# Row maxima sent one step earlier, query projections four steps later, in a one-core decoder layer

### What is the reference?

```python
def bitnet_linear(x, weight, scale_param):
    s = jnp.maximum(jnp.mean(jnp.abs(weight), axis=1), 1e-08)
    binary_w = jnp.sign(weight / s[:, None])
    y = jnp.einsum('bsi,oi->bso', x, binary_w)
    return y * (s * scale_param)[None, None, :]
...
k = jnp.repeat(k, N_REP, axis=1)
v = jnp.repeat(v, N_REP, axis=1)
scores = jnp.einsum('bhqd,bhkd->bhqk', q, k) / np.sqrt(HEAD_DIM)
attn = jax.nn.softmax(scores, axis=-1)
out = jnp.einsum('bhqk,bhkd->bhqd', attn, v)
return bitnet_linear(out, o_weight, o_scale)
...
x = x + _L0_attn_ref(_layernorm(x, axis=-1), ...)
x = x + _L0_xattn_ref(_layernorm(x, axis=-1), ctx_4096, ...)
x = x + _L0_ffn_ref(_layernorm(x, axis=-1), ...)
```

### What was edited?

`top` moves from the sixth to the fifth step of each unit. Half of the fourth projection of a group moves from ahead of the tile loop into its steps 0 to 3, and the projections behind it come four steps later each. Loads, norms and transposes of the next group come four steps later too, and its first three projections run from step 44 at one chunk a step, eight chunks to seven steps. In the first group the weight preparation is laid into other steps.

```diff
-    order += flip_sign(3) + key(0, 1) + top(0) + signs(4) + [("wload", OB)]
+    order += flip_sign(3) + key(0, 1) + top(0) + signs(4)
...
-    for part in q_parts(0, 3):
+    for part in q_parts(0, 3)[:4]:
         order += part
-    order += flip_sign(4)
...
-        for tq in range(4, KB):
+        for tq in range(3, KB):
             for c, part in enumerate(q_parts(g, tq)):
-                put((tq - 4) * UH + c, *part)
+                if tq > 3 or c > 3:
+                    put((tq - 3) * UH + c - 4, *part)
         if g == 0:
-            for tq, at in ((5, 1), (6, 9), (7, 17)):
+            put(2, *flip_sign(4))
+            put(1, ("wload", OB))
+            for tq, at in ((5, 5), (6, 13), (7, 21)):
                 put(at, *signs(tq))
                 put(at + 4, *flip_sign(tq))
                 if tq < 7:
-                    put(at + 1, ("wload", tq + 1))
-            for i, at in enumerate((3, 13, 21, 41, 44, 48, 52, 56)):
+                    put(at, ("wload", tq + 1))
+            for i, at in enumerate((9, 17, 25, 43, 46, 50, 54, 58)):
...
-            for i, at in ((1, 6), (2, 14), (3, 36), (4, 38), (5, 42), (6, 46), (7, 49)):
+            for i, at in ((1, 10), (2, 18), (3, 39), (4, 41), (5, 45), (6, 48), (7, 52)):
                 put(at, ("wload", OB + i))
         if g + 1 < NG:
             for m in range(3):
-                put(24 + m, ("load", "x", g + 1, m))
-                put(28 + m, ("norm", "x", g + 1, m))
-            put(33, ("load", "x", g + 1, 3))
-            put(36, ("norm", "x", g + 1, 3))
+                put(28 + m, ("load", "x", g + 1, m))
+                put(32 + m, ("norm", "x", g + 1, m))
+            put(37, ("load", "x", g + 1, 3))
+            put(40, ("norm", "x", g + 1, 3))
             for m in range(TILES):
                 for h in range(2):
-                    put(32 + 2 * m + h, *turn("x", g + 1, m, h))
+                    put(36 + 2 * m + h, *turn("x", g + 1, m, h))
             for tq in range(3):
                 for c, part in enumerate(q_parts(g + 1, tq)):
-                    put(40 + tq * UH + c, *part)
+                    put(min(44 + tq * 7 + c * 7 // 8, GROUP_HEADS - 1), *part)
...
-            if i % UH == 5 and i // UH + 1 < KV_HEADS:
+            if i % UH == 4 and i // UH + 1 < KV_HEADS:
                 step += top(g * KV_HEADS + i // UH + 1)
...
-            order += stream[6] + stream[7] + [("o_load", g, 3)]
-            for part in q_parts(n, 3):
-                order += part
+            order += stream[6] + q_parts(n, 3)[0] + q_parts(n, 3)[1] + stream[7] + [("o_load", g, 3)]
+            order += q_parts(n, 3)[2] + q_parts(n, 3)[3]
```

### What did one profiled run look like?

How to read it: one execution, slowest core, us unless ns; L and a number is a source line. 1 busy time by engine, 2 the same in 40 slices (tenths; PEclk the granted TensorE clock), 3 DMA queues, 4 the chain that set the end, 5 groups by cost and what they waited for, 6 DMA issues and landing times.

```text
span 1596.8 us, 22580 instructions
## 1 busy us (share of the span) xinstructions
PE 1409.5 (88%) x8423; PEld 989.6 (62%) x8423; DVE 936.7 (59%) x1643; ACT 707.6 (44%) x1584; POOL 483.1 (30%) x434
## 2 busy tenths in 40 slices
PE   5877899789978998687888989887899999999998
PEld 3545455545554555345766767675788888888886
DVE  5477555755565456454857758466374573673645
ACT  5164603441344124402765747475454444453442
POOL 2045402551254225611212112113252242252331
PEclk9998999899988998988999999998899999999999
DMA  5865454626451644136554636345610220220111
GB/s 185 115 117 128 94 84 97 114 41 114 99 108 29 113 107 61 41 139 178 145 146 106 176 90 171 93 106 155 234 55 1 78 81 1 79 80 0 67 66 53
DMA packets 94880, 157.54 MB, mean 99 GB/s; under 512 B 9910, under 2 KB 49076, under 8 KB 94772
## 3 DMA queue, kind: packets, MB, share of 16 engines
q1 hardware_dynamic: 94772, 156.11, 39.2%
HBM read 82.15 MB, written 25.17 MB: 67 GB/s over the span
## 4 chain that ended last, share of the span: by engine, by line
PE 67%; DVE 12%; DMA 8%; ACT 5%; issue 4%; SPq 3%; POOL 1%; DVEq 0%; ACTq 0%; POOLq 0%
PE bank L935 15%; PE bank L947 7%; PE bank L861 7%; PE bank L742 6%; PE bank L776 4%; DMA q_stack<-top_rows 3%; PE bank L920 3%; PE bank L696 3%; PE bank L756 3%; PE bank L875 3%; PE bank L789 2%; PE bank L819 2%; PE bank L960 2%; PE bank L846 2%; PE bank L802 2%
## 5 line engine op out<-in xcount | busy, mean ns | idle before, releaser
L1465 POOL TENSOR_TENSOR fold<-wide 128x512 f32<-128x512 f32 x128 | 163.0, 1274 | 321.0 <-ACT wide L1015 235.7
L1268 DVE TENSOR_REDUCE neg_top<-bank 128x2 f32<-128x512 f32 x256 | 171.3, 684 | 88.3 <-PE bank L756 87.6
L1015 ACT ACTIVATE wide<-bank 128x512 f32<-128x512 f32 x256 | 150.8, 596 | 146.7 <-PE bank L776 142.7
L776 PE MATMUL bank<-q_stack,k_stack 98*128 98x512 f32 x256 | 144.5, 567 | 61.3 <-DMA q_stack<-top_rows 59.9
L1537 POOL TENSOR_TENSOR v_lo<-v_all,v_hi 128x512 fp32r<-128x512 f32 x88 | 122.7, 1396 | 247.4 <-ACT v_hi L1100 247.4
L935 PE MATMUL bank<-pT_hi,v_hi 128*128 128x512 f32 x352 | 137.3, 390 | 2.6 <-POOL v_lo L1537 2.6
L935 PE MATMUL bank<-pT_hi,v_lo 128*128 128x512 f32 x352 | 137.1, 390 | 0.0
L935 PE MATMUL bank<-pT_lo,v_hi 128*128 128x512 f32 x352 | 137.0, 389 | 0.0
L1422 DVE SCALAR_TENSOR_TENSOR inner<-bank,b_cols,inner 128x512 f32<-128x512 f32 x88 | 66.0, 750 | 112.6 <-PE bank L935 109.3
L1032 ACT ACTIVATE wide<-bank,neg_max 128x256 f32<-128x256 f32 x256 | 120.0, 489 | 8.3 <-DVE neg_max L1298 8.3
L776 PEld LDWEIGHTS bank<-q_stack,k_stack 98*128 98x128 f32 x256 | 51.4, 202 | 106.5 <-DMA q_stack<-top_rows 71.2
(11 more groups left out here) (176 smaller groups left out, 3106.5 us busy)
## 6 DMA issues: line engine op xcount, KB each, us to landing
q_stack<-hi_lo SPq DMA_DIRECT2D x96, 256.0 KB, 5.6
xin<-x_scratch SPq DMA_DIRECT2D x33, 512.0 KB, 4.5
xq_stack<-xhi_lo SPq DMA_DIRECT2D x128, 128.0 KB, 2.4
x_res<-in_x SPq DMA_DIRECT2D x19, 512.0 KB, 4.6
x_scratch<-x_res SPq DMA_DIRECT2D x16, 512.0 KB, 2.7
xin<-in_ctx SPq DMA_DIRECT2D x16, 512.0 KB, 4.6
x_group<-x_scratch SPq DMA_DIRECT2D x32, 256.0 KB, 3.5
x_scratch<-x_group SPq DMA_DIRECT2D x32, 256.0 KB, 2.6
```

Of the source, the lines that this page charges most:

```text
L776: pe.matmul(tiles[m % 2][:, :], kst[0:SUB + 2, tq, b * SEQ + kt * P:b * SEQ + (kt + 1) * P], qst[U % Q_STACKS][0:SUB + 2, 2 * hp:2 * hp + ...
L1015: act.activation(PT[m % PT_RING][:, :], tiles[m % 2][:, :], ACT.Exp).then_inc(sem["tile_exped"], 1)
L1268: dve.tensor_reduce(neg_top[U % 2][:, r, b, :], tops[n % 2][:, :].rearrange("p (a b) -> p a b", a=QT), AX.X, ALU.max, negate=True).then_in ...
L1465: pool.tensor_tensor(fold[f % FOLD_RING][:, :], PT[2 * f % PT_RING][:, :], PT[(2 * f + 1) % PT_RING][:, :], ALU.add).then_inc(sem["folded" ...
```

### What were the times without the change?

| | us |
|---|---|
| median of three runs | 1609.73 |
| the profiled execution | 1598.57 |
| its span | 1596.8 |
| TensorE busy | 1409.5 (88%) |
| VectorE busy | 936.7 (59%) |
| ScalarE busy | 707.6 (44%) |
| the tile matmuls (L776), busy | 144.5 |
| idle before them | 61.3 |
| `q_stack<-hi_lo`, 96 copies of 256 KB, median issue to landing | 5.6 |

### What happened to the run time?

New time over old: 1.0111, so slower.

| | before | after |
|---|---|---|
| median, us | 1606.34 | 1627.23 |
| lowest to highest | 1598.57 to 1616.58 | 1621.6 to 1629.15 |
| span of the profiled execution | 1596.8 | 1623.3 |
| busy, TensorE | 1409.5 | 1422.0 |

The ratio is 1.0111, 95% interval 1.0079 to 1.0143: the change costs 1.1%, some 18 us. The medians of the table alone would give 1.3% (1627.23 / 1606.34); the ratio rests on more executions, 21 of the kernel after with a median of 1625.23 us. The prediction said 1647 us. The median before is not the 1609.73 us of the first three executions, as a fourth, 1602.94 us, has joined them.

A forecast was written before the change was run, and what follows sets the result against it. The prediction took TensorE to set the time, stopping only for maxima not landed before a unit's first tile. 50 us added less 12 us gained gave +38 on 1609.7, so 1647 us, range 1582 to 1692.

The forecast's parts named there:

- That the maxima would be ready sooner but land later: Before a unit's first tile: low half ready some 2.5 us sooner, copies landing at 441.6, 3.1 us later than 438.50.
- That 16 units lose 3.1 us each, 50 us in all: Units whose maxima's copies follow 768 KB of projection copies: 16 x 3.1 = 50 us added.
- the one place of that kind in the trace before: k_stack's copies at 64.75, followed at once by copies of maxima, which landed 6.6 to 7.0 us after issue.
- That four units wait some 6 us behind input loads and stay as they are: Four of the twenty units with copies in front already wait about 6 us behind input loads and should not change.
- That five units gain 12 us: About five units without copies in front lose their 2.3 us stop before the first tile, 12 us in all.
- the sum: 50 us added, 12 us gained: +38 us on 1609.7, predicted 1647 us.
- That moved PE work counts as nothing: The projection chunks that move are the same PE work in another place, counted as nothing.
- The other side, 1555 us if small copies are not held behind large ones: The 60 us of stops go, little replaces them, about 1555 us; chance of faster by over 1%: 0.24.

### Why the direction was right and the size too large

**The main cause.** The change is two parts that work against each other. Sending the row maxima one step earlier, alone, made the kernel 2.8% faster (1559.99 us against 1602.49). The four-step shift of the projections and of what goes with them, alone, made it 3.6% slower (1662.75 us); both together, 1.1% slower (1627.23 against 1606.34). So the shift costs 62 us on top of the earlier maxima (1.0111 - 0.9723 = 0.0388 of 1604). The part that makes the change a loss is the order of two groups of copies: the shift lets each projection's three 256 KB copies start just before the two 8 KB copies of the maxima for which TensorE stops, and these then landed 5.9 to 6.1 us after issue instead of 1.8. With only those issues swapped on SyncE, TensorE's stops before a unit's first tile (a unit is eight steps of the loop, and its first tile needs the maxima) fell from 55.3 to 4.0 us and the kernel took 1599.0 us, 0.9966 of the kernel before and no longer slower. That is 23 of the 62 us (1.0111 - 0.9966 = 0.0145); input loads that came four steps later are 11 more, and 28 are left open below.

**That the maxima would be ready sooner but land later: right.** In the unit compared, VectorE wrote the low half 2.6 us sooner, counted from the unit's first tile (7.9 us behind it instead of 10.6; 2.5 was forecast), and the next unit's first tile still stood 3.09 us instead of 2.26.

**That 16 units lose 3.1 us each, 50 us in all: the step that failed, by its size.** Over the same four groups, the sixteen units meant (those that end at the first tile of the second, third, fourth and sixth unit) grew by 17.8 us together, read from the starts of their first tiles. First, the unit was timed too late: from its first tile to the issue of the maxima the prediction had 9.6 us (425.2 to 434.8), the trace after has 8.4 (438.3 to 446.7), and the unit grew by 1.8 us, not 3.1. The landing was right: the second of the two copies landed 6.6 us after the first was issued, where 6.8 was forecast. That closeness is partly luck, as the 6.8 us came from the one place of that kind in the trace before, where older copies were still in flight too. Second, the four waits for the second unit's first tile cost nothing: in three groups the first unit also holds output projections and is long enough for the maxima to land in either kernel (22.8 and 23.1 us), and in the first group it went from 14.5 to 13.8 us. Third, the units before the sixth unit's first tile did not grow on average (-3.3, +1.0, -1.0 and +3.0 us). The loss is in the eight before the third and the fourth unit, 17.8 us.

**That four units wait some 6 us behind input loads and stay as they are: the wait was misread, and one unit was wrong.** Three had such stops (5.23, 5.25 and 6.00 us), but at two of them both copies landed 1.8 us after issue, and at the third one took 2.9 and the other 1.8. VectorE wrote the low half 5.2 to 6.8 us after the transpose, as norms of input tiles and the softmax finish lay between; in the third it also waited 1.5 us for a load just before. The stop of the second group in the kernel before:

```profile
303.37 0.28 PE L765 MATMUL bank<-ident,neg_top 128*16 128x128 f32 x1
...
308.57 0.27 DVE L1275 TENSOR_TENSOR top_rows<-bank,top_rows 16x128 fp32r<-16x128 f32 x1
...
310.74 0.79 PE L776 MATMUL bank<-q_stack,k_stack 98*128 98x512 f32 x1 [5.25 <-DMA q_stack<-top_rows]
```

With the maxima one step earlier and nothing else changed, these three stops fell to 0.3 us or less. The last group loads nothing ahead, its unit waited 2.51 us and grew from 13.4 to 17.5 us; the four grew by 3.9 us together.

**That five units gain 12 us: the stops went, most of the time did not.** The stops of 0.65, 1.66, 2.29 and 2.67 us before the seventh unit's first tile went, and the one before the eighth in the last group fell from 3.03 to 0.54 us, 9.7 us in all. The five units became shorter by only 2.0 us together; what fills them instead was not isolated. The other three eighth units stood at nothing in the sum. There the first query projection of the next group now ends two steps before the maxima, its copies are issued 0.7 to 1.3 us ahead of theirs, and the stops grew from 2.2 to between 3.06 and 3.47 us, the units by 4.8 us.

**That moved PE work counts as nothing: not shown right.** The sum had no term for the transpose of the maxima, which takes the bank given back one step before and waited 11.6 us for it in all. All units of the tile loop together grew by 24.4 us (about 17.8 + 3.9 - 2.0 + 4.8), against the +38 us of the sum. The direction was right for the reason given, from a sum whose largest term was near three times too large.

**The clock.** TensorE was busy 12.5 us longer with the same matmuls in the profiled execution, but this is not shown to be a cost of the change: over many executions the median of its granted clock was 0.955 in the kernel after and 0.952 in the kernel before, and with the stops gone the busy time was still 1420.7 us instead of 1422.0. In the shift alone, where the stops before tiles are 34.0 us longer, the granted clock did fall, to 0.940, and TensorE was busy 25.3 us longer.

**The other side, 1555 us if small copies are not held behind large ones: not this kernel.** With the small copies issued first, so that they landed in 1.8 us again, the changed kernel took 1599.0 us, as other waits took the place of the stops. As a price of the stops it is fair: the kernel without copies in front, the earlier maxima alone, took 1559.99 us. A second issuing engine did not make the condition true either: with the small copies issued from ScalarE, in a queue of their own, they took 6.3 to 6.6 us to landing and the kernel 1636.71 us. The Trainium skill, "DMA: Bandwidth & Descriptors", section "Issuing engines are not separate DMA queues", says that copies from any issuing engine end up on the same 16 DMA engines and interleave there; the trace agrees that a second issuing engine buys nothing, 6.3 to 6.6 us beside 5.9 to 6.1.

**What stays open.** With the copies swapped the kernel was still 39 us (0.9966 - 0.9723 = 0.0243 of 1604) over the one with the earlier maxima alone. Of these, 11 us were VectorE standing at norms behind input loads: with three loads issued four steps earlier the kernel took 1588.11 us. For the other 28 us the traces give two candidates, which overlap and were not tested. The first group lasts 177.2 us to the next group's first tile with the copies swapped and 160.8 with the earlier maxima alone, 16 us more; the moved weight preparation lies there, but it was not put back alone. And in each of the first three groups TensorE waits 3.6 to 4.1 us to transpose the fourth input tile, whose load still lies behind query copies, 11.5 us in all and none with the earlier maxima alone. These are single traces: the same order of work in the first group took 177.2 us in one and 180.4 in another. The bank wait was not isolated either: putting the transpose a step later took only 2.8 us of it away, and stops came back in its place.

### What carries over to other kernels?

A small copy on which an engine stops is worth no more than the moment at which it enters the DMA engines: look at what was issued just before it (here three copies of 256 KB, which took 7.9 us from the first issue to the last landing), not only at when its data are ready. When a schedule is rotated, check each latency-critical copy against the bulk copy that now precedes it, and issue the small one first or keep a gap of some steps. And when such a stop is taken away, look for the next load on the same path, as it may take back a good part of the gain.

### What did the runs show of the hardware?

- A copy of 8 KB issued behind 768 KB of copies from `hi_lo` to `q_stack` landed after 5.9 to 6.1 us in the unit compared, with nothing in front after 1.8, and from a second issuing engine, in a second queue, after 6.3 to 6.6.
- A stop of 3.09 us was followed by a granted clock of 0.66 over 5 us and one of 2.26 us by 1.00, but one of 1.71 us by 0.66 and one of 3.01 us by 1.00. In the shift alone, 34.0 us of added stops went with 25.3 us of added busy time and a granted clock of 0.940 instead of 0.952. The Trainium skill, "TensorE: Matmul & The Clock Gate", section "What's actually happening", says that the array's clock is gated by how busy it has been lately and rises with activity; in the shift alone, the trace agrees.
